# Reordering the weight-magnitude sums of an adaLN block: half the slabs after the modulation blocks, four buffers instead of two

**Profile.** The page is one execution under the profiler, slowest core; times in us unless marked ns, Lnnn a source line. Parts: engine busy times, 40 slices in busy tenths (PEclk is TensorE's granted clock), DMA queues, the critical chain, the costliest instruction groups (busy, mean ns, idle before and its releaser), DMA issues.

```text
span 3362.3 us, 14945 instructions; the slowest of 8 cores (3343.1 to 3362.3 us)
## 1 busy us (share of the span) xinstructions
PE 984.4 (29%) x3428; PEld 351.1 (10%) x3428; DVE 1388.8 (41%) x1164; ACT 579.7 (17%) x476; POOL 293.2 (9%) x204
## 2 busy tenths in 40 slices
PE   2344415544221001545454400110101011017445
PEld 0000102211100000212111100000000000002111
DVE  1000141434435676333333321477676767760111
ACT  0211132343442111111111100201011010100000
POOL 0000001111100000111111144100000000000000
PEclk9666657777665555777777755555555555559778
DMA  6444101011000000111111134111101011118666
GB/s 216 174 175 171 66 0 56 19 38 38 0 25 0 0 0 13 57 56 57 57 57 55 51 112 143 57 44 50 62 31 62 31 62 44 50 66 284 222 228 225
DMA packets 70696, 265.47 MB, mean 79 GB/s; under 512 B 7504, under 2 KB 7888, under 8 KB 64208
## 3 DMA queue, kind: packets, MB, share of 16 engines
q1 hardware_dynamic: 35744, 155.20, 13.2%
q0 software_dynamic: 18304, 67.12, 5.7%
q10 hardware_dynamic: 16560, 42.19, 3.7%
HBM read 214.15 MB, written 50.33 MB: 79 GB/s over the span
## 4 chain that ended last, share of the span: by engine, by line
DVE 38%; PE 22%; DMA 17%; ACT 9%; issue 6%; POOL 5%; DVEq 1%; ACTq 0%; SPq 0%; POOLq 0%
DVE X L100 16%; DVE Hh L100 10%; PE PB L990 9%; DVE SC L100 7%; DMA RB<-w2qsp 5%; DMA SC<-w2T 4%; PE PB L709 4%; PE PB L306 3%; ACT SC L100 3%; PE PB L1188 2%; POOL W1Q L100 2%; PE PB L1228 2%; DMA M<-w2qsp 2%; ACT WSB L100 2%; POOL X L100 2%
## 5 line engine op out<-in xcount | busy, mean ns | idle before, releaser
L990 PE MATMUL PB<-Hh,W1Q 128*128 128x512 bf16 x1024 | 293.4, 457 | 524.2 <-POOLq L56 524.2
L100 DVE TENSOR_TENSOR SC<-PB,BS 128x512 f32<-128x512 f32 x160 | 110.6, 692 | 604.5 <-PE PB L990 329.8
L709 PE MATMUL PB<-Hh,WSB 128*128 128x512 bf16 x768 | 194.7, 421 | 229.3 <-POOLq L56 163.3
L100 DVE TENSOR_TENSOR X<-X 128x2048 bf16<-128x2048 bf16 (+1 forms) x120 | 206.8, 1723 | 14.8 <-DVE X L100 1.6
L990 PEld LDWEIGHTS PB<-Hh,W1Q 128*128 128x128 bf16 x1024 | 113.9, 114 | 703.3 <-issue 628.7
L100 ACT ACTIVATE X<-SC,CPF 128x512 bf16<-128x512 f32 x128 | 92.4, 722 | 497.4 <-DVEq L56 497.4
L100 DVE TENSOR_SCALAR X<-X 128x2048 bf16<-128x2048 bf16 (+1 forms) x145 | 139.0, 958 | 52.3 <-ACTq L56 35.8
L100 ACT ACTIVATE X<-X 128x4096 bf16<-128x4096 bf16 (+1 forms) x24 | 73.1, 3048 | 488.5 <-DVEq L56 487.5
L1188 PE MATMUL PB<-Hh,M 128*128 128x512 bf16 x128 | 43.7, 516 | 388.0 <-DVEq L56 388.0
L1188 PE MATMUL PB<-X,RB 128*128 128x512 bf16 x128 | 48.7, 564 | 365.9 <-DVEq L56 365.9
L100 DVE TENSOR_TENSOR Hh<-Hh 128x4096 bf16<-128x4096 bf16 x56 | 128.4, 2292 | 5.8
(11 more groups left out here) (165 smaller groups left out, 1412.1 us busy)
## 6 DMA issues: line engine op xcount, KB each, us to landing
X<-h1qsp SPq DMA_DIRECT2D x96, 512.0 KB, 6.2
SC<-w1T POOLq DMA_DIRECT2D x32, 512.0 KB, 9.2
SC<-w2T ACTq DMA_DIRECT2D x16, 1024.0 KB, 8.9
WSTG<-w1T SPq DMA_DIRECT2D x32, 512.0 KB, 3.2
h1sp<-X POOLq DMA_DIRECT2D x32, 512.0 KB, 2.9
WSTG<-w2T SPq DMA_DIRECT2D x8, 2048.0 KB, 7.6
WSTG<-wmodT SPq DMA_DIRECT2D x6, 2048.0 KB, 9.5
SC<-wmodT SPq DMA_DIRECT2D x12, 1024.0 KB, 10.0
```

What stands on the lines that cost most here:

```text
L100: ins = f(*a, **k)
L709: E.matmul(PB[pp + gi][:, :], WSB[:, gi * 1024 + k * 128: gi * 1024 + (k + 1) * 128], ntile(Hh, k, j), start=(k == 0), stop=(k == KC - 1)),
L990: E.matmul(PB[jp][:, :], w1q[pp][:, k * 128:(k + 1) * 128], ntile(Hh, k, j), start=(k == 0), stop=(k == KC - 1)),
```

**Old kernel.**

| what | before |
|---|---|
| median of 3 runs | 3365.73 us (3360.71 to 3374.03) |
| profiled execution, its own time | 3363.88 us |
| its span, slowest core | 3362.3 us |
| cores | 3343.1 to 3362.3 us, granted clock 0.647 to 0.649 |
| TensorE matmul busy | 984.4 us (29%) |
| VectorE busy | 1388.8 us (41%) |
| ScalarE busy | 579.7 us (17%) |
| GpSimd busy | 293.2 us (9%) |
| DMA | 265.47 MB, mean 79 GB/s |

**Computes.**

```python
def bitlinear(x, W, b):                      # x: tokens x features
    w_scale = clip(mean(abs(W)), EPS, None)  # one number for the whole matrix
    Wq = clip(round(W / w_scale), -1, 1) * w_scale
    x_scale = clip(max(abs(x), -1), EPS, None)
    xq = clip(round(x * (127 / x_scale)), -128, 127) * (x_scale / 127)
    return xq @ Wq.T + b

# x: (8, 2048, 1024); c: (8, 1024); wmod: (1024, 6144); W1: (4096, 1024); W2: (1024, 4096)
sa, ca, ga, sb, cb, gb = split(silu(c) @ wmod, 6)
ga, gb = sign(ga) * max(|ga|, 0.25), sign(gb) * max(|gb|, 0.25)
h = layernorm(x) * (1 + ca) + sa
x = x + ga * mixer(h, W_f, W_i, W_h)         # gated recurrence along the sequence
h = layernorm(x) * (1 + cb) + sb
x = x + gb * bitlinear(gelu(bitlinear(h, W1, b1)), W2, b2)
```

**Change tried.** The loop over the twelve modulation blocks now emits one W1 slab with each of blocks 0 to 9 and one W2 unit with each of blocks 0 to 5. The other 22 slabs and 10 units are emitted behind the step that derives the modulation vectors. The absolute values get four output buffers for each matrix (W2's lie in the then unused X2), and ScalarE waits for the sums of the output four places back instead of the newest sum. Loads of the late slabs and units use four staging buffers, two of them being those of the modulation weights, once these are free. Each W2 load is still issued by ScalarE right ahead of the activations that read it.

```diff
-    wabs_stage = [SC[4][:, 0:1024], SC[4][:, 1024:2048]]
-    wabs_b = [WSB[:, 0:1024], WSB[:, 1024:2048]]
-    w2abs_stage = [SC[0], SC[1]]
-    w2abs_b = [WSB[:, 2048:3072], WSB[:, 3072:4096]]
+    wabs_stage = [SC[4][:, 0:1024], SC[4][:, 1024:2048],
+                  SC[3][:, 0:1024], SC[3][:, 1024:2048]]
+    wabs_b = [WSB[:, i * 1024:(i + 1) * 1024] for i in range(4)]
+    w2abs_stage = [SC[0], SC[1], WSTG[:, 0:2048], WSTG[:, 2048:4096]]
+    w2abs_b = [X2[:, 6144 + i * 1024:6144 + (i + 1) * 1024] for i in range(4)]
...
     def emit_w1_slab(s):
-        w = []
-        if s >= 2:
-            w = [("sAC", w1actn[s - 2])]
-        slw = "sLWa" if s % 2 == 0 else "sLWb"
+        if s < 10:
+            st = s % 2
+            w = [("sAC", w1actn[s - 2])] if s >= 2 else []
+        elif s < 12:
+            st = s % 4
+            w = [("sMD", 12)]
+        else:
+            st = s % 4
+            w = [("sAC", w1actn[s - 4])]
+        slw = ["sLWa", "sLWb", "sLWc", "sLWd"][s % 4]
...
-        wsMM = [("sM1", p.cnt["sM1"])] if s >= 2 else []
+        ob = s % 4
+        wsMM = [("sM1", w1mm[s - 4])] if s >= 4 else []
...
     def emit_w2_unit(t):
         if t < 2:
+            st = t % 2
             w2w = [("sDV", xcast_done)]
+        elif t < 6:
+            st = t % 2
+            w2w = [("sAC", w2actn[t - 2])]
+        elif t < 8:
+            st = t % 4
+            w2w = [("sMD", 11)]
         else:
-            w2w = [("sAC", w2actn[t - 2])]
...
+            st = t % 4
+            w2w = [("sAC", w2actn[t - 4])]
...
         for h in range(2):
-            wv2 = [("sW2", w2n)] if h == 0 else []
-            if t >= 1:
-                wv2 += [("sM2", p.cnt["sM2"])]
...
+            a = 2 * t + h
+            ob = a % 4
+            wv2 = [(sw2, w2n)] if h == 0 else []
+            if a >= 4:
+                wv2 += [("sM2", w2mm_abs[a - 4])]
...
-    w1n, w2n_ = 0, 0
     for j in range(12):
         emit_mod_block(j)
-        while w1n < ((j + 1) * HC) // 12:
-            emit_w1_slab(w1n)
-            w1n += 1
-        while w2n_ < ((j + 1) * 16) // 12:
-            emit_w2_unit(w2n_)
-            w2n_ += 1
+        if j < 10:
+            emit_w1_slab(j)
+        if j < 6:
+            emit_w2_unit(j)
...
     p.on("vector", derive, wait=[("sDV", modc_done)], inc=("sDV", 1))
+
+    for r in range(11):
+        emit_w1_slab(10 + 2 * r)
+        emit_w1_slab(11 + 2 * r)
+        if r < 10:
+            emit_w2_unit(6 + r)
```

More of the change, by code:

```diff
@@ L241, in build_nc @@
     semnames = ["sBR", "sMD", "sM1", "sM2", "sM3", "sLXa", "sLXb", "sCN", "sWMa", "sWMb", "sLWa", "sLWb",
-                "sMW", "sW1a", "sW1b", "sW2", "sSP", "sSPa", "sSPb", "sRDa", "sRDb",
+                "sMW", "sW1a", "sW1b", "sW2", "sW2b", "sW2c", "sW2d", "sLWc", "sLWd", "sSP", "sSPa", "sSPb", "sRDa", "sRDb",
                 "sFINa", "sFINb", "sMM", "sDV", "sAC", "sPL",
@@ L319, in emit_mod_block @@
         mod_ev[j] = p.cnt["sDV"]
-    wabs_stage = [SC[4][:, 0:1024], SC[4][:, 1024:2048]]
-    wabs_b = [WSB[:, 0:1024], WSB[:, 1024:2048]]
-    w2abs_stage = [SC[0], SC[1]]
-    w2abs_b = [WSB[:, 2048:3072], WSB[:, 3072:4096]]
+    wabs_stage = [SC[4][:, 0:1024], SC[4][:, 1024:2048],
[3 more added lines that the diff above has]
+    w2abs_b = [X2[:, 6144 + i * 1024:6144 + (i + 1) * 1024] for i in range(4)]
     w2actn = {}
     w1actn = {}
+    w1mm = {}
+    w2mm_abs = {}
     def emit_w1_slab(s):
-        w = []
-        if s >= 2:
-            w = [("sAC", w1actn[s - 2])]
-        slw = "sLWa" if s % 2 == 0 else "sLWb"
-        p.on("gpsimd", lambda E, s=s: E.dma_start(out=wabs_stage[s % 2],
-                                                  in_=w1T[s]),
+        if s < 10:
[8 more added lines that the diff above has]
+        slw = ["sLWa", "sLWb", "sLWc", "sLWd"][s % 4]
+        p.on("gpsimd", lambda E, s=s, st=st: E.dma_start(
+            out=wabs_stage[st], in_=w1T[s]),
              wait=w, inc=(slw, 16), dma=True)
-        wsMM = [("sM1", p.cnt["sM1"])] if s >= 2 else []
-        p.on("scalar", lambda E, s=s: E.activation(
-            wabs_b[s % 2], wabs_stage[s % 2], AF.Abs),
+        ob = s % 4
+        wsMM = [("sM1", w1mm[s - 4])] if s >= 4 else []
+        p.on("scalar", lambda E, s=s, st=st, ob=ob: E.activation(
+            wabs_b[ob], wabs_stage[st], AF.Abs),
             wait=[(slw, p.cnt[slw])] + wsMM, inc=("sAC", 1))
@@ L343, in emit_w1_slab @@
         for h in range(2):
-            p.on("tensor", lambda E, s=s, h=h: E.matmul(
+            p.on("tensor", lambda E, s=s, h=h, ob=ob: E.matmul(
                 PB[4 + h][0:1, :], ONESCb[:],
-                wabs_b[s % 2][:, h * 512:(h + 1) * 512],
+                wabs_b[ob][:, h * 512:(h + 1) * 512],
                 start=(s == 0), stop=(s == HC - 1)),
@@ L349, in emit_w1_slab @@
                 inc=("sM1", 1))
+        w1mm[s] = p.cnt["sM1"]
     def emit_w2_unit(t):
         if t < 2:
+            st = t % 2
             w2w = [("sDV", xcast_done)]
-        else:
-            w2w = [("sAC", w2actn[t - 2])]
-        p.on("scalar", lambda E, t=t: E.dma_start(
-            out=w2abs_stage[t % 2],
+        elif t < 6:
[4 more added lines that the diff above has]
+            w2w = [("sMD", 11)]
+        else:
+            st = t % 4
+            w2w = [("sAC", w2actn[t - 4])]
+        sw2 = ["sW2", "sW2b", "sW2c", "sW2d"][t % 4]
+        p.on("scalar", lambda E, t=t, st=st: E.dma_start(
+            out=w2abs_stage[st],
             in_=w2T[t // 2][:, (t % 2) * 2048:(t % 2) * 2048 + 2048]),
-            wait=w2w, inc=("sW2", 16), dma=True)
-        w2n = p.cnt["sW2"]
+            wait=w2w, inc=(sw2, 16), dma=True)
+        w2n = p.cnt[sw2]
         for h in range(2):
-            wv2 = [("sW2", w2n)] if h == 0 else []
-            if t >= 1:
-                wv2 += [("sM2", p.cnt["sM2"])]
-            p.on("scalar", lambda E, t=t, h=h: E.activation(
-                w2abs_b[h], w2abs_stage[t % 2][:, h * 1024:(h + 1) * 1024],
+            a = 2 * t + h
[3 more added lines that the diff above has]
+                wv2 += [("sM2", w2mm_abs[a - 4])]
+            p.on("scalar", lambda E, t=t, h=h, st=st, ob=ob: E.activation(
+                w2abs_b[ob], w2abs_stage[st][:, h * 1024:(h + 1) * 1024],
                 AF.Abs), wait=wv2, inc=("sAC", 1))
@@ L369, in emit_w2_unit @@
             for q in range(2):
-                p.on("tensor", lambda E, t=t, h=h, q=q: E.matmul(
+                p.on("tensor", lambda E, t=t, h=h, q=q, ob=ob: E.matmul(
                     PB[6][0:1, :], ONESCb[:],
-                    w2abs_b[h][:, q * 512:(q + 1) * 512],
+                    w2abs_b[ob][:, q * 512:(q + 1) * 512],
                     start=(t == 0 and h == 0 and q == 0),
@@ L376, in emit_w2_unit @@
                     inc=("sM2", 1))
+            w2mm_abs[a] = p.cnt["sM2"]
         w2actn[t] = p.cnt["sAC"]
-    w1n, w2n_ = 0, 0
     for j in range(12):
         emit_mod_block(j)
-        while w1n < ((j + 1) * HC) // 12:
-            emit_w1_slab(w1n)
-            w1n += 1
-        while w2n_ < ((j + 1) * 16) // 12:
-            emit_w2_unit(w2n_)
-            w2n_ += 1
+        if j < 10:
+            emit_w1_slab(j)
+        if j < 6:
+            emit_w2_unit(j)
     mod_rows_done = p.cnt["sDV"]
-    mm_w1abs = ("sM1", p.cnt["sM1"])
-    mm_w2abs = ("sM2", p.cnt["sM2"])
     def modr_piece(t):
@@ L428, in build_nc @@
     p.on("vector", derive, wait=[("sDV", modc_done)], inc=("sDV", 1))
+    for r in range(11):
[3 more added lines that the diff above has]
+            emit_w2_unit(6 + r)
+    mm_w1abs = ("sM1", p.cnt["sM1"])
+    mm_w2abs = ("sM2", p.cnt["sM2"])
     def ws1_fin(E):
```

**Estimate beforehand.** The prediction took the early chain to be bound by ScalarE and TensorE taking turns: 331 us would become 273 us, 58 us less, plus up to 7 us of overlap; taking off 56 us gave 3310 us, range 3288 to 3338.

**Effect.** Run time went down by 2.3%.

The changed kernel takes 3289.13 us, the median of 8 runs (3285.55 to 3294.59); the kernel before, run beside it, 3366.21 us (3360.71 to 3374.48). The ratio is 0.9769 with a 95% interval of 0.9754 to 0.9784: 77 us less. The profiled execution took 3289.45 us, with a span of 3287.8 us.

What follows compares the result with a forecast made beforehand.

Steps and rivals of the forecast that it cites:

- That the loads stay: First 400 us: the change leaves the sixteen exposed W2 loads as they are; before, loads held 121 us on the chain.
- The first six blocks: Modulation blocks 0 to 5: ScalarE sets the pace, 13.5 us each with about 9 us of load, so 81 us.
- The last six blocks: Modulation blocks 6 to 11: paced by their own weights' load (9.2 us) or TensorE, 9.5 us, so 57 us.
- The tail: Behind the last block: 5 us for the first slab, ten rounds of load and four activations 127 us, last slabs 3 us.
- The steps of the modulation: Small modulation steps from 398 to 405 us before: they now overlap, saving up to 7 us more.
- The sum: First 400 us: 58 us less plus up to 7 us of overlap, cut to 56 us because the first loads collide.
- The way to the other side: ScalarE still waits for TensorE: blocks 0 to 5 keep 27.6 us each, tail rounds add 168 us, 3425 us; slower 0.04.

**Why the time fell by 77 us.**

**The main cause.** Before the change ScalarE and TensorE took turns: ScalarE waited for the newest column sum, and with several slabs to a modulation block that sum stood behind the block in TensorE's order. So the W2 loads (121 us on the chain) and the modulation blocks (101 us) came one after the other. After the change ScalarE waits 0.3 us for TensorE in this stretch, against 127 us before (106 and 21 us for the two kinds of sums), and the blocks hold 36 us of the chain. The loads did not get shorter; they hold 134 us. With four output buffers and the wait for the sum four places back alone, in the old order, the kernel took 3281 us, as little as with the whole change (3289 us; the intervals overlap), and no block was left on the chain. So taking ScalarE's wait out from behind the blocks gives the whole gain by itself, and moving the slabs behind the blocks was not needed. The new order is another way to a part of the same gain: with it alone, each wait being for the newest sum, ScalarE still waited 65 us for sums and the kernel took 3309 us, 58 us less than before. Moving the slabs behind the blocks even costs something: the stretch from the first block to the layernorm sums took 248 to 255 us on the eight cores with the buffers and the wait alone and 264 to 272 us with the whole change. No run had two output buffers with a wait two places back, so whether four are needed is not shown.

**That the loads stay: right.** The prediction held that the change leaves the W2 loads exposed, because ScalarE still issues each one right before the activations that need it. They take 134 us of the chain after the change. With the ten late ones issued by SyncE, up to four ahead, the kernel took 3227 us, and ScalarE no longer waited for W2 in the tail, the stretch behind the last modulation block. The Trainium skill, "DMA: Bandwidth & Descriptors", section "Rules for kernel authors", says to issue a DMA early, compute, and wait for it late, so that "the fixed setup cost overlaps"; the run agrees and shows more than the setup, as whole loads, 5 to 9 us each on the chain before they were issued ahead, passed beneath other work.

**The first six blocks: the time right, in part by luck.** 81 us were forecast, six rounds at ScalarE's pace of 13.5 us, 9 us of it a load. From the start of block 0 at 65.37 us to that of block 6 at 144.65 us it was 79 us. But the first load began at 58.95 us, ahead of block 0; counted from there a round took 14.3 us, with loads of 10.2 us in the mean. Four of the six loads took 11.0 to 13.3 us, with the DMA engines busy all the time (a share of 0.97 or more), as modulation weights were loaded beside them; the two others took 6.7 and 6.2 us at shares of 0.77 and 0.62. So the loads cost 7 us more than was put in, and the early start of the first one made up for it.

**The last six blocks: 8 us too long.** They were put at 57 us, 9.5 us each, by the 9.2 us load of their own weights or by TensorE. They took 49 us, 8.2 us each: one such load of 9.49 us was on the chain, and then blocks of 7.04 us followed each other about 8.1 us apart, the loads beneath them. The load does not set the pace, since the weights have two buffers and one load passes beneath the block ahead; the 1.1 us between blocks are mostly VectorE copying out the last block's row. The prediction's 8.4 us for a block was the mean of the twelve blocks before; in the stretches from the middle of them TensorE was granted 0.66 and 0.69 of its clock. With less idle time between the blocks it was granted 0.92. The Trainium skill, "TensorE: Matmul & The Clock Gate", section "What's actually happening", says that "the default state is throttled, and activity releases the throttle"; the trace agrees, with 0.66 where TensorE kept waiting for ScalarE and 0.92 where one block followed the other.

**The tail: right.** For the slabs and units behind the last block 135 us were forecast; from the end of the blocks to the last sum it was 138 us. The ten loads took 4.9 to 9.2 us, 7.3 us in the mean, where 7.5 us were put in.

**The steps of the modulation: right.** These small steps between the last sum and the layernorm sums were to overlap with the tail, for up to 7 us. The gap between the last sum and the next matmuls went from 12 to 5 us.

**The sum: too careful by a discount.** The terms made 65 us; the prediction then took 56 us "as the first loads collide". These 9 us are the largest part of the 21 us by which 3310 us lay above 3289 us. No row carried that discount. The loads did collide, for 7 us, but the first of them ran ahead of block 0, so nothing of it was lost; and the last six blocks, 8 us shorter than forecast, came on top. The stretch from the first modulation block to the layernorm sums went from 343 us (67.17 to 410.41) to 271 us (65.37 to 336.86), 72 us. Another 2 us lie ahead of it; their cause stays open. What comes behind it took as long as before, 2952 us and 2951 us, so the gain went through to the end whole. These are the slowest cores of the two profiled executions, 74.5 us apart; the medians are 77 us apart.

**The way to the other side: not met.** The prediction named one way to a slower kernel, 3425 us: if ScalarE went on waiting for TensorE, the first six blocks would keep 27.6 us each and the loads of the tail would take 11.6 us. The kernel with the new order and the old wait comes nearest to it: ScalarE went on waiting, 65 us, yet the first six blocks took 84 us together, the tail's loads 5.0 to 7.7 us, and the kernel was faster than before by 58 us.

**What to carry to other kernels.**

When two engines pass buffers in a ring, wait for the use that frees the buffer, not for the newest count: the newest count ties the producer to whatever stands ahead of the consumer's last instruction, here an 8 us block each time. Look also at which engine issues a load. Here the loads that ScalarE issued right before it needed the data stayed exposed with four staging buffers as with two; issued by SyncE, which was free to run ahead, those of the tail were hidden. Take the price of a matmul block from a stretch as dense as the one that it will run in.

**What was not expected.**

Two things. The four buffers with the older wait, in the old order, were at least as good as the whole change: 3281 us against 3289 us, with the stretch of the sums some 17 us shorter on the traces.

And a modulation block, fp32 matmuls with a single output row, took 7.04 us among the late blocks, at a granted clock of 0.92 (the mean of that stretch), and 8.4 us in the mean before, with 0.66 and 0.69 in the stretches shown. About 1.4 us a block is a second gain of the denser order, but only where the blocks are on the chain, which is among the last six.
